# A fused token mixer and block-quantised FFN on eight cores: the last four of 32 weight units quantised after the attention, straight into the resident weight

## The diff under test

Units 28 to 31 are no longer quantised in the attention. Units 28 and 29 are done by VectorE right after it, units 30 and 31 between the folds of the hidden absolute values in tile 0's first product. Their int16 and bf16 values are written at their place in WpjT, so that they are not stored and read back; their maxima come from one VectorE reduction of the f32 stage instead of ScalarE's absolute values and VectorE's folds. The other units' parts are spread over the eight attention steps as three and two by turns. Units 30 and 31 share stage 1, since x tile 4 is loaded where stage 0 was. The read-back of WpjT has three pieces instead of four.

```diff
--- before.py
+++ after.py
@@ -75,6 +75,7 @@
 NSEQ = 32
+NSP = 28
 
@@ -238,7 +239,10 @@
     sc32 = sb("sc32", (128, 32), BF16, es_f)
-    th_pad = sb("th_pad", (128, 208), F32, es_f)
+    wam_d = sb("wam_d", (128, 64), F32, es_f)
+    wrs_d = sb("wrs_d", (128, 64), I32, es_f)
+    wsc_d = sb("wsc_d", (128, 64), BF16, es_f)
+    th_pad = sb("th_pad", (128, 48), F32, es_f)
     bpj_t = sb("bpj_t", (128, 1024), F32, es_f)
@@ -366,10 +370,18 @@
 
+    def wslot(n):
+        return n % 2 if n < 30 else 1
+
+    def wload(n):
+        return n // 2 + 1 if n < 30 else n - 14
+
     def wstage(n):
-        return wst.ap()[:, 2048 * (n % 2):2048 * (n % 2) + 2048]
+        return wst.ap()[:, 2048 * wslot(n):2048 * wslot(n) + 2048]
 
     def wqs(n):
+        if n >= NSP:
+            return WpjT.ap()[:, 2048 * SEQ[n]:2048 * SEQ[n] + 2048]
         return wq.ap()[:, 2048 * (n % 2):2048 * (n % 2) + 2048]
@@ -454,16 +466,18 @@
                     tr_x(e, 1)
-        for n in range(28, NSEQ):
-            load_wu(e, n + 2)
-            store_wu(e, n)
-        for mt in range(4):
-            if mt >= 2:
-                tr_x(e, mt)
-            e.wait_ge(s_lo, mt + 1)
-            e.dma_start(out=lo_s[mt], in_=Lo.ap()[:, D * mt:D * mt + D]).then_inc(lo_st, 16)
-        e.wait_ge(wq_st[1], 16 * NSEQ // 2)
+        store_lo(e, 0)
+        tr_x(e, 2)
+        load_x(e, 4)
+        store_lo(e, 1)
+        load_wu(e, 30)
+        store_lo(e, 2)
+        store_lo(e, 3)
+        tr_x(e, 3)
+        e.wait_ge(wq_st[0], 16 * NSP // 2)
+        e.wait_ge(wq_st[1], 16 * NSP // 2)
         e.dma_start(out=bpj_t.ap(), in_=bpj_h).then_inc(b_ld, 16)
+        load_wu(e, 31)
         e.wait_ge(v_wfree, NSEQ)
@@ -473,7 +487,7 @@
         for i in range(NT):
-            if i + 2 < NT:
+            if 1 <= i < NT - 2:
                 load_x(e, 2 * i + 4)
@@ -515,11 +529,15 @@
         elif n < 4:
-            e.wait_ge(v_wfree, NSEQ - 1)
+            e.wait_ge(v_wfree, 29)
         else:
...
                     in_=xis(n), transpose=True).then_inc(xt_tr[a], 16)
+
+    def store_lo(e, mt):
+        e.wait_ge(s_lo, mt + 1)
+        e.dma_start(out=lo_s[mt], in_=Lo.ap()[:, D * mt:D * mt + D]).then_inc(lo_st, 16)
 
@@ -557,11 +575,9 @@
     def load_wu(e, n):
-        if n >= NSEQ:
-            return
         if n >= 2:
-            e.wait_ge(v_wfree, n - 1)
-        e.dma_start(out=wstage(n), in_=wsrc(SEQ[n])).then_inc(wst_ld[n % 2], 16)
+            e.wait_ge(v_wfree, n - 1 if n < 30 else n)
+        e.dma_start(out=wstage(n), in_=wsrc(SEQ[n])).then_inc(wst_ld[wslot(n)], 16)
 
@@ -657,11 +673,9 @@
         e.wait_ge(lo_st, 16 * 4)
-        e.wait_ge(wq_st[0], 16 * NSEQ // 2)
-        e.wait_ge(wq_st[1], 16 * NSEQ // 2)
-        for b in range(4):
-            if b == 3:
-                e.wait_ge(v_xfree, 4)
+        e.wait_ge(wq_st[0], 16 * NSP // 2)
+        e.wait_ge(wq_st[1], 16 * NSP // 2)
+        for b in range(3):
             e.dma_start(out=WpjT.ap()[:, 8192 * b:8192 * b + 8192].rearrange(
@@ -975,7 +989,8 @@
         if c == 0 and i == 0:
-            e.wait_ge(wp_ld, 64)
+            e.wait_ge(wp_ld, 48)
+            e.wait_ge(v_wq, NSEQ)
         e.wait_ge(v_hq, 4 * i + c + 1)
@@ -1052,7 +1067,8 @@
         wi = wqs(n).bitcast(I16)
-        rs = wrs.ap().bitcast(F32)
+        am, ri, sc = (wam, wrs, wsc) if n < NSP else (wam_d, wrs_d, wsc_d)
+        rs = ri.ap().bitcast(F32)
         wr16 = wrs.ap().bitcast(BF16)[:, 0:64]
@@ -1062,10 +1078,13 @@
             src, dsti, dst = tok3(st, 64), tok3(wi, 64), tok3(wqs(n), 64)
-            scb = wsc.ap().unsqueeze(1).broadcast_to([128, 32, 64])
-        if part == 0 and u >= 16:
-            e.wait_ge(wst_ld[n % 2], 16 * (n // 2 + 1))
-            e.tensor_reduce(wam.ap(), red, axis=AX.X, op=AluOpType.max,
+            scb = sc.ap().unsqueeze(1).broadcast_to([128, 32, 64])
+            rsb = rs.unsqueeze(1).broadcast_to([128, 32, 64])
+        if part == 0 and (u >= 16 or n >= NSP):
+            e.wait_ge(wst_ld[wslot(n)], 16 * wload(n))
+            if n == NSP:
+                e.wait_ge(wq_st[0], 16 * NSP // 2)
+            e.tensor_reduce(am.ap(), red, axis=AX.X, op=AluOpType.max,
                             apply_absolute_value=True)
@@ -1075,7 +1094,7 @@
                                    op0=AluOpType.max, op1=AluOpType.max).then_inc(v_wab, 1)
-        elif part == 1 and u < 16:
+        elif part == 1 and u < 16 and n < NSP:
             e.drain()
@@ -1089,16 +1108,16 @@
             e.drain()
-            e.tensor_scalar_max(wam.ap(), wam.ap(), TINY)
+            e.tensor_scalar_max(am.ap(), am.ap(), TINY)
             e.drain()
-            e.tensor_scalar(wam.ap().bitcast(I32), wam.ap().bitcast(I32), EXPMASK, None,
+            e.tensor_scalar(am.ap().bitcast(I32), am.ap().bitcast(I32), EXPMASK, None,
                             op0=AluOpType.bitwise_and)
             e.drain()
-            e.tensor_scalar_mul(wsc.ap(), wam.ap(), 0.125)
-            e.tensor_scalar(wrs.ap(), wam.ap().bitcast(I32), -1.0, RS_K,
+            e.tensor_scalar_mul(sc.ap(), am.ap(), 0.125)
+            e.tensor_scalar(ri.ap(), am.ap().bitcast(I32), -1.0, RS_K,
                             op0=AluOpType.mult, op1=AluOpType.add)
             e.drain()
-            if n >= 2:
+            if 2 <= n < NSP:
                 e.wait_ge(wq_st[n % 2], 16 * (n // 2))
@@ -1224,6 +1243,8 @@
             dve_ab(e, 0, q)
+            if q % 2 == 1 and q < 13:
+                dve_w(e, 90 + q // 2)
             if q == 13:
@@ -1473,9 +1494,11 @@
             dve_norm(e, b)
-            for p in range(4):
-                dve_w(e, 64 + 4 * b + p)
+            for p in range(64 + (5 * b + 1) // 2, 64 + (5 * b + 6) // 2):
+                dve_w(e, p)
+        dve_wu(e, 28)
         dve_xq(e, 2)
+        dve_wu(e, 29)
         dve_xq(e, 3)
@@ -1579,7 +1602,7 @@
         if i == 0 and q == 0:
-            e.wait_ge(v_wab, 16)
+            e.wait_ge(v_wab, NSP - 16)
         if i >= 1:
@@ -1594,7 +1617,7 @@
         if m == 2:
-            e.wait_ge(v_wq, NSEQ)
+            e.wait_ge(v_wq, NSP)
         if m >= 3:
@@ -1700,8 +1723,8 @@
         act_xn(e, 3)
-        pre = {0: 22, 1: 23, 2: 24, 4: 27, 5: 28, 7: 31}
-        mid = {2: 25, 3: 26, 5: 29, 6: 30}
+        pre = {0: 22}
+        mid = {1: 23, 2: 24, 3: 25, 4: 26, 5: 27}
         for b in range(8):
...
                 act_wab(e, pre[b])
```

## What the kernel has to compute

```python
def block_quant(v, m_bits, bk):
    *lead, K = v.shape
    vb = v.reshape(*lead, K // bk, bk)
    amax = jnp.max(jnp.abs(vb), axis=-1, keepdims=True)
    tiny = jnp.asarray(2.0 ** (-126), v.dtype)
    e = jnp.floor(jnp.log2(jnp.maximum(amax, tiny)))
    scale = jnp.exp2(e - m_bits)
    q = jnp.round(vb / scale) * scale
    ...
    return q.reshape(v.shape)

def lowprec_linear(x, w, b, m_bits, bk):
    xq = block_quant(x, m_bits, bk)
    wq = block_quant(w, m_bits, bk)
    return jnp.einsum('bsk,nk->bsn', xq, wq) + b

def ffn(x, w_fc, b_fc, w_proj, b_proj):      # w_fc (4096, 1024), w_proj (1024, 4096)
    h = lowprec_linear(x, w_fc, b_fc, 3, 32)
    h = jax.nn.gelu(h, approximate=False)
    return lowprec_linear(h, w_proj, b_proj, 3, 32)

xn = _layernorm(x, axis=-1)
s = _L0_attn_ref(xn, ...)
g = silu(ffn(xn, ...))
x = x + s * g
```

## Where the time went without the edit

| | |
|---|---|
| time, median of two runs | 1411.21 us (1410.73 to 1411.7) |
| the profiled execution | 1414.39 us, span of its slowest core 1412.8 us |
| spans of the eight cores | 1402.5 to 1412.8 us, granted clock 0.942 to 0.946 |
| PE, DVE, ACT busy over the span | 1254.1, 1018.1, 655.4 us |
| idle time of PE ahead of the first product's matmuls, whole run | 0.6 us, waiting for ACT `h_t` L1587 |

### Its profile

One profiled execution on the slowest core, in us unless ns is written; L12 is line 12 of the kernel. 1 busy time (PEld: TensorE's weight loads), 2 busy tenths in 40 slices (PEclk: granted clock), 3 DMA queues, 4 the chain that ended last, 5 costly groups with the idle time before them and its releaser, 6 DMA issues.

```text
span 1412.8 us, 24235 instructions; the slowest of 8 cores (1402.5 to 1412.8 us)
## 1 busy us (share of the span) xinstructions
PE 1254.1 (89%) x8301; PEld 814.3 (58%) x8336; DVE 1018.1 (72%) x1422; ACT 655.4 (46%) x1245; POOL 58.8 (4%) x100
## 2 busy tenths in 40 slices
PE   2868898989255499999999999999999999999997
PEld 1445555554123287668567576685675766856753
DVE  6477877676878727876867768768677687687757
ACT  6545656434445366346254263462542634625411
POOL 2400110010000000000000000000000000000000
PEclk9989999998555599999999999999999999999999
DMA  8966685688686382131232321312322223123121
GB/s 198 215 195 206 166 239 163 152 202 237 190 264 227 127 249 95 53 112 48 74 98 61 82 76 53 113 52 69 98 61 83 78 50 113 57 64 98 47 87 62
DMA packets 83111, 173.58 MB, mean 123 GB/s; under 512 B 40365, under 2 KB 42478, under 8 KB 78894
## 3 DMA queue, kind: packets, MB, share of 16 engines
q1 hardware_dynamic: 71150, 144.50, 33.6%
q0 software_dynamic: 11840, 27.53, 9.3%
HBM read 132.94 MB, written 42.21 MB: 124 GB/s over the span
## 4 chain that ended last, share of the span: by engine, by line
PE 75%; DVE 9%; DMA 6%; DVEq 4%; issue 3%; ACT 2%; another core or an unknown queue 0%; POOL 0%; SPq 0%; ACTq 0%; POOLq 0%
PE psA L967 31%; PE psB L984 29%; PE psA L834 4%; DMA gow<-gwT 3%; PE psB L863 2%; DMA wst<-wpjP 2%; DVE wq L1088 1%; PE psA L863 1%; PE psA L803 1%; DVEq L1311 1%; PE psA L694 1%; DVE Hg L1381 1%; PE psA L995 1%; DVE wq L1106 1%; DVE wq L1103 1%
## 5 line engine op out<-in xcount | busy, mean ns | idle before, releaser
L967 PE MATMUL psA<-xqT_t,WfcT 128*128 128x256 bf16 x3840 | 426.4, 273 | 0.6 <-ACT h_t L1587 0.6
L984 PE MATMUL psB<-WpjT,hq_t 128*128 128x512 bf16 x1920 | 417.0, 379 | 0.0
L967 PEld LDWEIGHTS psA<-xqT_t,WfcT 128*128 128x128 bf16 x3840 | 375.7, 98 | 53.3 <-issue 0.9
L1587 ACT ACTIVATE h_t<-psA,bfc_t 128x256 f32<-128x256 f32 x512 | 214.6, 473 | 331.7 <-PE psA L967 325.2
L984 PEld LDWEIGHTS psB<-WpjT,hq_t 128*128 128x128 bf16 x1920 | 187.9, 98 | 223.3
L1148 DVE TENSOR_TENSOR acc_t<-acc_t,ab_t 128x512 bf16<-128x512 bf16 x224 | 95.3, 425 | 150.7 <-ACT ab_t L1600 143.0
L1174 DVE TENSOR_TENSOR hq_t<-h_t,rsb_t 128x2048 int16<-128x2048 f32 x64 | 146.5, 2289 | 50.7 <-PE psB L984 48.3
L1600 ACT ACTIVATE ab_t<-h_t 128x512 bf16<-128x512 f32 x256 | 160.4, 633 | 2.5 <-DVE acc_t L1148 2.5
L1608 ACT ACTIVATE xa_t<-xa_t,nmr_t,rstd_t 128x1024 f32<-128x1024 f32 x28 | 34.7, 1239 | 108.2 <-DMA xa_t<-x 108.2
L1178 DVE TENSOR_TENSOR hq_t<-hq_t,scb_t 128x2048 bf16<-128x2048 int16 x64 | 78.4, 1225 | 5.9
L863 PE MATMUL psB<-pwi_sb,Hbi 128*116 128x512 bf16 x256 | 61.5, 396 | 5.6 <-DMA pwi_sb<-pwiT 5.6
(11 more groups left out here) (176 smaller groups left out, 1335.0 us busy)
## 6 DMA issues: line engine op xcount, KB each, us to landing
xt<-x SPq DMA_DIRECT2D x32, 512.0 KB, 8.0
wst<-wfcP SPq DMA_DIRECT2D x16, 1024.0 KB, 9.6
wst<-wpjP SPq DMA_DIRECT2D x16, 1024.0 KB, 7.8
x_t<-x SPq DMA_DIRECT2D x30, 512.0 KB, 3.6
out<-x_t SPq DMA_DIRECT2D x30, 512.0 KB, 2.6
xa_t<-x SPq DMA_DIRECT2D x28, 512.0 KB, 3.7
wfc_s<-wq SPq DMA_DIRECT2D x16, 512.0 KB, 7.6
wpj_s<-wq SPq DMA_DIRECT2D x16, 512.0 KB, 7.1
```

What stands on the lines that cost most here:

```text
L967: last = e.matmul(psA.ap()[:, 512 * (q % 4) + TT * r: 512 * (q % 4) + TT * r + TT], WfcT.ap()[:, 1024 * t + 128 * s:1024 * t + 128 * s + 128],
L984: last = e.matmul(bankB(2 * a + nh), hq_t.ap()[:, TT * t + 128 * a:TT * t + 128 * a + 128], wp4[:, 8 * nh:8 * nh + 8, t, :], start=(t == 0 ...
L1587: last = e.activation(h_t.ap()[:, TT * t:TT * t + TT], psA.ap()[:, 512 * (q % 4) + TT * r: 512 * (q % 4) + TT * r + TT], AF.Gelu, bias=bfc ...
```

## On the chip

The edit hardly moved the run time (-0.47%).

The changed kernel takes 1404.56 us (median of nine runs), the kernel before beside it 1411.10 us (median of eight): ratio 0.9953, 95% interval 0.9942 to 0.9964. It is faster by about half a per cent. The profiled execution took 1404.21 us, with spans of 1398.1 to 1402.7 us on the eight cores, against 1402.5 to 1412.8 before.

The account below looks back on a forecast made before the run. VectorE and the unit loads bound the attention; TensorE is full from 500 us on. 1411 - 20 + 8 = 1399 us, range 1388 to 1409; faster by over 2% 0.05, within 2% 0.93, slower by over 2% 0.02.

Parts of the forecast that it names:

- 20 us gained: Attention: with 11 us a step and the last wait gone, the last normalisation comes at about 460 instead of 480 us.
- 8 us given back: Tile 0: VectorE stands still for unit 31's load, then has 6.8 us of parts and eight folds before the first hidden quantisation.
- a chain of their own: Attention: maxima, exponentials, transposes and next scores take 10.4 us a step, against 13.65 us measured before the change.
- the last wait for a load: Attention: the chain's 7.13 us wait for the last load of a second-weight unit goes.
- the pieces that it lists for a unit: Attention, VectorE: about 7 us a unit, from 1.85 + 0.23 folds, 0.8 scales, 2.29 and 1.23 multiplies; about 28 us go.
- VectorE behind the attention: After the attention: two units and two x tiles take 29 us, against 27.5 us until the first fold; nothing lost.
- Tile 0: First product: unit 31's load starts only after unit 30's int16 multiply, taking perhaps 10 us; no slack, 8 us lost.
- strongest way to end slower: Attention stays tied to its loads, 5 us gained, and the shared stage costs 15 us in tile 0: 1421 us.
- WpjT in time: Read-back of WpjT: comes in time, since a quarter less is read and it is needed 50 us later.

## Looking back

### Why the prediction was right in its direction, and which term was mis-sized

**The kernel became faster because the attention got 22.4 us shorter, and only by 0.5% because tile 0 and the tile behind it gave 15.3 us back.** The prediction had the same two terms, 20 us gained and 8 us given back, for 1399 us; measured were 1404.56 us against 1411.10. The range, 1388 to 1409 us, holds that, but of the 12 us forecast as the net gain only 6.5 came. Two errors met there, the gain being larger than forecast and the loss much larger: the first made good some of the second.

**The attention.** The prediction said that a step would fall from 13.65 to about 11 us, since maxima, exponentials, transposes and next scores form a chain of their own of 10.4 us, and that the last wait for a load would go. Measured, from the first to the last softmax normalisation: 71.3 us on all eight cores where it had been 90.8 to 95.6, steps of 10.56 us and a last one of 7.9, with VectorE waiting for TensorE's scores. The mechanism held, and the gain was 2.4 us above the forecast in the mean (4.3 us on core 0, from whose trace the forecast was read). Two of its sums were loose: the pieces that it lists for a unit add up to 6.4 us, not 7, and seven steps of 11 us instead of 13.65 save 18.6 us, not 20.

What the prediction put down to less VectorE work and to the last load takes something else as well, as a pair of runs showed. ScalarE makes the absolute values of a unit in a pass that waits for the unit's load; before, most of these passes stood in its queue ahead of PT, the copy of the transposed exponentials out of PSUM that the next product of the step needs, and the change also moved three of them (units 23, 24 and 27) behind the exponentials. The prediction has no term for that. In the kernel before, with these passes moved but all four parts a step kept, the attention stayed at 92.9 us and the time at 1410.82 us. In the changed kernel, with the parts moved but two of the three passes put back ahead of PT, the attention took 78.8 to 81.0 us, which is 13.9 us less than before in the mean, and the kernel 1414.33 us, since tile 0 still gave its 15 us back. So in the means of the cores the place of the passes alone gained 0.8 us of the attention, the parts with only one of the three passes moved 13.9 us, and the whole change 22.4 us.

**VectorE behind the attention.** The prediction counted 29 us of work for two units and two x tiles, against 27.5 us until the first fold of the hidden absolute values, and took the delay for nothing. It was 31.3 us from the last normalisation (`Ob`) to the first fold on every core, since each unit's maxima took 3.6 us instead of about 2.1. The verdict stands all the same: with units 30 and 31 left out and the read-back of WpjT kept clear of the bias load, the first hidden quantisation came 31.8 us after the last evacuation of the output projection, exactly as before the change.

**Tile 0: the term that was mis-sized.** The prediction saw that unit 31 shares its stage with unit 30, that its load can start only behind that unit's int16 multiply, and that the first hidden quantisation has no slack. It put 8 us on all of this. The wait for the load alone was that large: 11.0 us in flight, 7.8 us of idle VectorE. With a stage of its own for unit 31 the kernel took 1397.32 us, and the stretch from the last evacuation to the first hidden quantisation fell from 45.1 to 37.8 us, 7.3 us less. But the term had to hold two things more:

- VectorE's own work on the two units did not fit between the folds. The folds leave about 1.3 us of each 1.75 us free, some 20 us over the product, of which 3.7 us are gone since VectorE came in that much later; the two units take about 16 us (3.7 + 3.2 + 1.2 each), in pieces of up to 3.7 us. With only three buffers of absolute values ScalarE stood still meanwhile, 11.5 us in seven waits on one core of the run with a stage of its own. With the early load and without the two reductions of 3.7 us the stretch was 31.8 us, as before the change, and the kernel took 1388.29 us: 6.0 us of the stretch were this work. Whether its sum or the length of its single pieces did it stays open, since the reductions were both. The prediction had sized the maxima from the fold that they replaced, 1.85 + 0.23 us; the reduction of the f32 stage takes 3.6.
- Behind the stall TensorE came back at a lower clock. Its granted clock was 0.67 and 0.65 in the 10 us around its restart, of 1.00 before the change, and 192 matmuls that had taken 21.1 us took 23.1. From the first hidden quantisation to the end it was 882.3 us instead of 880.3. In the two runs where TensorE waited no more than 0.3 us (without units 30 and 31, and with unit 31's own stage but without the two reductions), the clock stayed at 1.00 and the same stretch was 880.0 us. The Trainium skill, "TensorE: Matmul & The Clock Gate", Part 1, describes this: the array's clock has two levels, 1.2 and 2.4 GHz, and goes by how busy the array has been. The trace agrees, with averages between the two levels over the stretch in which it changes over.

7.3 + 6.0 + 2.0 = 15.3 us, where the prediction had 8. Its strongest way to end slower had 15 us for this price, together with a gain of only 5 us in the attention. That size came true by chance, as it stood for the shared stage alone, which cost 7.3 us; the small gain in the attention did not come. The measured terms, 22.4 gained and 15.3 lost, leave 7.1 us; with 0.7 us from the stretches ahead of and behind the attention the mean span fell by 7.6 us, within rounding, and the measured time of the slowest core by 6.5 us.

**WpjT in time.** The prediction said that the read-back, a quarter smaller, would not be waited for. That held: no trace has a wait of TensorE for it. But it did hold up something else. In the run without units 30 and 31 in which nothing else held it back it started 6 us sooner, ahead of the bias, and the bias took 21.7 us to land instead of 5.4; VectorE waited 6.7 us for it.

### What to carry to other kernels

Before work is moved into a stretch where an engine looks idle, lay it into the gaps one by one: here about 16 us of work in a stretch with some 17 us of gaps left still cost 6 us. Single instructions of 3.7 us in gaps of 1.3 us, with a ring of three buffers behind them, are the likely reason, not tested apart from the sum. Two units that share a stage are serialised by their load as well as by their work, and a spare buffer that is dead just then (half of the hidden quantised tile) brought 7.3 us back. Where one engine's in-order queue holds a pass that waits for a DMA, its place matters as much as the amount of work: move the pass behind what the chain needs, and relieve the other engine too. Here the move alone gained 0.8 us of the attention, the relief with two passes left in the way 13.9 us, and both together 22.4 us.

### What the runs showed of the hardware that was not expected

A VectorE reduction over the same 2048 f32 values per partition to 64 maxima takes 2.28 us when each group of 32 is contiguous (first weight) and 3.57 to 3.69 us when the step within a group is 64 values (second weight), as the trace of the changed kernel has them side by side:

```profile
L1087 DVE TENSOR_REDUCE wam<-wst x16: 2274/2286/2286, 49.2 to 308.0; 128x64 f32<-128x2048 f32 x16
L1087 DVE TENSOR_REDUCE wam_d<-wst x4: 3573/3637/3692, 460.2 to 506.0; 128x64 f32<-128x2048 f32 x4
```

The columns are the shortest, median and longest duration in ns, the first and last start in us, and the form. The Trainium skill, "SBUF — State Buffer", section "Door 1: The DMA port swizzle", says that consecutive accesses outside one 16-byte line of SBUF pay a penalty, so that only short steps are free; the direction agrees, and that this is the cause was not tested by a run of its own.

A stall of TensorE costs more than its length: 5.6 us of waiting ahead of the restart were followed by about 2 us lost to the lower clock. Where the bias load collided with the read-back, 3.5 us of waiting on one core were followed by 64 matmuls in 8.6 us instead of 7.0. And the attention's length became the same on all eight cores (71.2 to 71.3 us, from a spread of 4.8 us) once no load stood on its chain. In the kernel before with ScalarE's passes moved behind the exponentials it was the same too, 92.8 to 92.9 us, at its full length: in this kernel the spread between cores came from waits for loads.
